# The low part of h1 subtracted by POOL in place of DVE, in an adjacency and expert-mixture kernel

## The edit

POOL, which only added the residual in the loop, now also does the 256 subtractions that make h1l, one per unit, each after DVE's cast of that unit; DVE goes straight from the cast to the weighting of z2. The tile's residual addition comes after its eighth subtraction, and the one for tile 0, with the wait for the mixed bias, after the sixth subtraction of tile 0.

```diff
@@ block.gpsimd
-            pool.wait_ge(s_bo, 1)
-            residual(0, 0)
+            def split1_lo(t, e):
+
+                pool.wait_ge(s_h1h, unit(t, e) + 1)
+                nc.gpsimd.tensor_tensor(h1l[:, e % 2], z1[:], h1h[:, e % 2].bitcast(F32),
+                                        ALU.subtract).then_inc(s_h1l, 1)
 
             def tile(t, half, par):
+                for e in range(E):
+                    split1_lo(t, e)
+                    if is_first(t) and e == 5:
+                        pool.wait_ge(s_bo, 1)
+                        residual(0, 0)
                 if not is_last(t):
                     residual(t + 1, 1 - par)
 
@@ block.vector, split1
                 nc.vector.tensor_copy(h1h[:, e % 2], z1[:]).then_inc(s_h1h, 1)
-                dve.wait_ge(s_h1h, i + 1)
-                nc.vector.tensor_tensor(h1l[:, e % 2], z1[:], h1h[:, e % 2].bitcast(F32),
-                                        ALU.subtract).then_inc(s_h1l, 1)
```

## The program it belongs to

```python
x = x + gnn(layernorm(x), adj, ...)
# then x = x + ffn(layernorm(x), ...):
feat = jnp.mean(x, axis=0)
w = softmax(feat @ Wr + br)
h = einsum('bfd,edh->bfeh', x, W1) + b1
h = relu(bn(h, g1, be1, m1, v1))           # h1
h = einsum('bfeh,ehk->bfek', h, W2) + b2
h = relu(bn(h, g2, be2, m2, v2))           # h2
y = einsum('bfeh,ehd->bfed', h, Wo) + bo
return einsum('bfed,fe->bfd', y, w)
```

## The kernel as it stood

| | before |
|---|---|
| time, median of 3 runs | 2498.47 us (2491.35 to 2500.14) |
| span of the profiled execution | 2497.7 us; the time of that execution is not listed apart from the three above |
| PE busy | 2464.2 us, 99% of the span |
| PE weight loads | 2001.2 us, 80% |
| DVE busy | 1729.5 us, 69% |
| ACT busy | 1156.9 us, 46% |
| POOL busy | 326.7 us, 13% |
| chain that ended last | PE 87%, DVE 1%, POOL 1% |
| mean granted TensorE clock | 0.985 of full speed |
| `L754` DVE subtraction of h1 (128x1024) | x256, 314.7 us, mean 1229 ns |
| `L452` POOL residual addition (128x1024) | x16 and x16, 46.5 and 46.0 us, mean 2909 and 2877 ns |

### Profiler output for the unedited kernel

How to read it: one execution, slowest core, us unless ns; L and a number is a source line. 1 busy time by engine, 2 the same in 40 slices (tenths; PEclk the granted TensorE clock), 3 DMA queues, 4 the chain that set the end, 5 groups by cost and what they waited for, 6 DMA issues and landing times.

```text
span 2497.7 us, 31847 instructions
## 1 busy us (share of the span) xinstructions
PE 2464.2 (99%) x11166; PEld 2001.2 (80%) x11166; DVE 1729.5 (69%) x2170; ACT 1156.9 (46%) x1695; POOL 326.7 (13%) x354
## 2 busy tenths in 40 slices
PE   8999999999999999999999999999999999999998
PEld 6666668888888888888888888888888888888887
DVE  6999976666666666666666666666666666666665
ACT  5767754444444444444444444444444444444443
POOL 5777640000000000000000000000000000000000
PEclk9888989999999999999999999999999999999999
DMA  3433410000000000000000000000000000000000
GB/s 109 135 118 122 138 44 18 5 14 17 17 17 17 17 17 17 17 17 17 17 17 8 8 17 17 17 17 17 17 17 17 17 17 17 17 17 4 13 17 17
DMA packets 50621, 74.19 MB, mean 30 GB/s; under 512 B 2930, under 2 KB 42402, under 8 KB 50594
## 3 DMA queue, kind: packets, MB, share of 16 engines
q1 hardware_dynamic: 50290, 73.57, 8.8%
q10 hardware_dynamic: 304, 0.27, 0.0%
HBM read 40.28 MB, written 33.55 MB: 30 GB/s over the span
## 4 chain that ended last, share of the span: by engine, by line
PE 87%; DVE 1%; issue 1%; POOL 1%; ACT 0%; POOLq 0%; ACTq 0%; DVEq 0%
PE bank L933 28%; PE bank L926 28%; PE bank L928 28%; PE bank L919 1%; PE bank L861 1%; PE bank L874 0%; POOL rstd L403 0%; PE bank L910 0%; DVE bn L649 0%; ACT x_buf L545 0%; DVE t_buf L686 0%; DVE t_buf L674 0%; ACT t_buf L490 0%; PE bank L982 0%; POOL var_eps L400 0%
## 5 line engine op out<-in xcount | busy, mean ns | idle before, releaser
L573 ACT ACTIVATE z<-bank,bn_shift,bn_scale 128x512 f32<-128x512 f32 x1024 | 799.2, 781 | 1063.3 <-PE bank L933 1036.3
L762 DVE TENSOR_TENSOR z<-z,w_bcast 128x1024 f32<-128x1024 f32 x256 | 313.6, 1225 | 177.1 <-ACT z L573 177.1
L752 DVE CAST h1h<-z 128x1024 fp32r<-128x1024 f32 x256 | 179.0, 699 | 322.5 <-ACT z L573 322.5
L926 PE MATMUL bank<-h1h,w_hi 128*128 128x512 f32 x1024 | 399.0, 390 | 2.4 <-DVE h1h L752 2.4
L926 PE MATMUL bank<-h2h,w_hi 128*128 128x512 f32 x1024 | 398.5, 389 | 0.9 <-DVE h2h L767 0.9
L928 PE MATMUL bank<-h1h,w_lo 128*128 128x512 f32 x1024 | 398.8, 389 | 0.0
L928 PE MATMUL bank<-h2h,w_lo 128*128 128x512 f32 x1024 | 398.4, 389 | 0.0
L769 DVE TENSOR_TENSOR h2l<-z,h2h 128x1024 fp32r<-128x1024 f32 x256 | 378.3, 1478 | 8.7
L754 DVE TENSOR_TENSOR h1l<-z,h1h 128x1024 fp32r<-128x1024 f32 x256 | 314.7, 1229 | 8.8
L933 PE MATMUL bank<-h1l,w_hi 128*128 128x512 f32 x1024 | 316.3, 390 | 1.0 <-DVE h1l L754 1.0
L933 PE MATMUL bank<-h2l,w_hi 128*128 128x512 f32 x1024 | 315.6, 389 | 0.1
(11 more groups left out here) (124 smaller groups left out, 2783.2 us busy)
## 6 DMA issues: line engine op xcount, KB each, us to landing
x_ring<-in_x_dram SPq DMA_DIRECT2D x32, 512.0 KB, 4.5
x_scratch<-x_buf SPq DMA_DIRECT2D x32, 512.0 KB, 3.1
x_even<-x_scratch SPq DMA_DIRECT2D x16, 512.0 KB, 3.2
x_odd<-x_scratch SPq DMA_DIRECT2D x16, 512.0 KB, 3.3
out_dram<-x_even SPq DMA_DIRECT2D x16, 512.0 KB, 3.0
out_dram<-x_odd SPq DMA_DIRECT2D x16, 512.0 KB, 3.0
w_raw<-in_L_ffn_W_dram SPq DMA_DIRECT2D x16, 256.0 KB, 4.5
w_raw<-in_L_ffn_Wo_dram SPq DMA_DIRECT2D x8, 256.0 KB, 4.7
```

Source lines behind the costliest of these rows:

```text
L573: nc.scalar.activation(z[:, c * R:(c + 1) * R], bank[:, 2 * layer + c, :], ACT.Relu, bias=bn_shift[:, layer, i:i + 1], scale=bn_scale[:, l ...
L752: nc.vector.tensor_copy(h1h[:, e % 2], z1[:]).then_inc(s_h1h, 1)
L762: nc.vector.tensor_tensor(z, z, w_bcast[:, e:e + 1, :].to_broadcast([P, KC * Q, N]), ALU.mult).then_inc(s_z2w, 1)
L926: nc.tensor.matmul(dst, w_at(w_hi, n, e, c, h), hi[:, rows], start=(first and c == 0), stop=False)
```

## Timing with the edit

About level: a run takes 0.17% more time than it did.

| | before | after |
|---|---|---|
| median | 2495.89 us (18 runs) | 2499.81 us (18 runs) |
| ratio to before | | 1.0017, 95% interval 1.0009 to 1.0025 |
| span of the profiled execution | 2497.7 us | 2497.0 us |
| DVE busy | 1729.5 us | 1484.9 us |
| POOL busy | 326.7 us | 952.0 us |

The loss is about 4.2 us (0.0017 x 2495.89; the medians differ by 3.9), 2.2 to 6.2 by the interval. The two profiled spans, 0.7 us apart the other way, do not show it: in the profile of after, phase A, which the change does not touch and whose last work runs to about 340 us, happened to be 5.4 us shorter (PE's first matmul on h1h starts at 334.01 us, before at 339.42; over all five traces of this document, one of each kernel, at 332.0 to 339.4). So the traces are compared by distances from such a mark.

A forecast was written before the change was run, and what follows sets the result against it. The prediction took the expert loop to be bound by TensorE (PE). It summed 2498.5 - 0 + 0, less 1 for DVE's relief at the start, to 2497.5 us, range 2490 to 2506.

The forecast's parts named there:

- PE would lose nothing in the running loop: Expert loop: PE waits for none of the 256 subtractions moved from DVE (315 us); PE loses 0.
- the allowance for the start of the loop: Start of the loop: 1 us either way allowed; the sum enters it as 1 us less.
- DVE's relief: Start of the loop: DVE, freed of subtractions, was to save 1 us of the total.
- forecast at 2.9 us: One subtraction on POOL: estimated at 2.9 us, the time of its residual addition over the same 128x1024.
- the forecast 2.3: Slack in us between POOL's end at about 1542.2 and ACT's next write of z1 at 1544.54.
- an addition or subtraction on DVE stands still while POOL works: Expert loop: z2's weighting would end at about 1543.4, not 1542.5; h2's cast slips 0.2 us, absorbed by the loop.
- The last unit of a tile was forecast to run 1.5 us over: Tile's last slot: POOL 5.8 us plus DVE 3.9, 9.7 against 8.2; the excess repaid in the next slot.
- The strongest way to slower: Blocked slots reach PE once per tile with 1.5 us: 31 tiles, 46 us, 2545 us; slower overall given 0.10.

## Afterwards

### Why the prediction was wrong: the loop as forecast, its start off by five microseconds

The main cause: the kernel became 0.17% slower (ratio 1.0017, 1.0009 to 1.0025, about 4.2 us) because the very first of the 256 subtractions had to queue on POOL behind the last work of phase A, and PE waited 5.25 us for it instead of 1.04. That is 4.2 of the 4.7 us by which the start of the loop grew in the traces. With only that one operation moved to POOL, and the other 255 on DVE, the ratio was 1.0021 (1.0011 to 1.0031) and the wait 5.24 us. With only that one left on DVE, and the other 255 on POOL, it was 1.0005 (0.9993 to 1.0016) and the wait 1.03 us.

- **That PE would lose nothing in the running loop was right.** From the second tile's transposes to the last transposes of y PE took 2106.30 us before and 2106.32 after, and it waits for nothing between 395 and 2400 us in either trace.
- **The step that failed was the allowance for the start of the loop, 1 us either way, entered in the sum as a gain of 1 us for DVE's relief; the traces show a loss of 4.7 us there.** It was worked out from no rows. PE's waits at the start already had one of 1.0 us for the first low part of h1, which says that a delay of that operation is PE's delay. And POOL's queue was to be read for the same moment: in the trace of before, DVE's first cast of h1 ends at 339.36 us and POOL's last work of phase A at 344.62, 5.3 us later. In the trace of after the cast ended at 333.96, and POOL needed 4.1 us more: the rest of the last weights' low part (to 335.10) and the four small operations that norm the last quad. The wait grew by 5.25 - 1.04 = 4.2 us, as much as the measured loss. With the first subtraction ahead of those four operations the wait was 3.23 us and the ratio 1.0010 (1.0001 to 1.0019).
- **That the time came near the forecast is in part luck.** The forecast of 2497.5 us is 2.3 below the measured 2499.81, but its base, the median of three runs, was 2498.47, and the median of 18 runs of the same kernel is 2495.89. Forecast was a change of -1 us, measured one of about +4.2.
- **The relief of DVE did come and was worth nothing.** DVE ended its last sum over the tokens earlier relative to its cast (3.43 us behind the cast's end after, 4.54 before), but PE's transposes of that sum stand behind its layer 2 of the first unit, which was waiting for POOL. Before the change, too, the sum was ready at 343.90 and PE came to it only at 345.22.
- **POOL's subtraction was forecast at 2.9 us and took 2.39.** The 2.9 came from a residual addition whose recorded time seems to hold a wait: DVE's cast was under way for the first 0.66 us of its 2.91. The first tile's residual addition in the same trace, which began at 371.95 with DVE idle, took 2.40. So ACT, which overwrites z1 next, came 2.8 us after POOL's end (1540.99 to 1543.81), not the forecast 2.3. The Trainium skill's "GPSIMD Engine Reference", section 3.1, gives a fp32 tensor_tensor add of 2048 elements as 1.96 times slower on GpSimd (POOL) than on DVE. The trace agrees, 2391 / 1229 = 1.95.
- **That an addition or subtraction on DVE stands still while POOL works was right, and too narrow.** The weighting of z2, ready at 1540.55, ended at 1542.08, 1.09 us after POOL's subtraction; that is the forecast blocking. But the cast stood still as well (0.69 to 2.35 us, ending 0.54 us after the residual addition), and POOL seems to wait for DVE likewise: the residual addition took 3.38 us, and the weighting ran until 1.13 us after its start. Nor was the blocking free everywhere: in the first tile the second low part of h1 on POOL stretched the weighting to 1.85 us, and PE lost 0.4 us there once (7.44 to 7.83 us between two of its marks; 7.41 with the first subtraction alone on POOL). The Trainium skill's "SBUF — State Buffer", section "Who interferes with whom", says that GpSimd and DVE share a port pair under an exclusive lock, that a DVE instruction with two SBUF inputs contends there with GpSimd's reads, and that beside a DVE instruction in a 2-port mode the second to issue blocks fully. The order in these rows agrees; ports and modes show in none.
- **The last unit of a tile was forecast to run 1.5 us over; it ran over by nothing** (next cast of h1 after 8.26 us, and after 8.25 in the same unit before the change). The forecast added 5.8 us for POOL's two operations and 3.9 for DVE's to 9.7. Free of DVE's share, POOL's took 2.39 and 2.25 us (3.38 less the 1.13 in which the weighting ran), which is about 1.2 of the 1.5 us.
- **The strongest way to slower named the wrong place:** blocked units that reach PE once per tile, 46 us. In the running loop they never reached PE; slower came from the start alone.

### What to carry to other kernels

When an operation is moved to an engine that has slack in the loop, read that engine's queue at the loop's first pass too: an engine that works in program order brings the tail of the phase before with it, and here one operation of 256, 4.1 us late, made nearly the whole difference. A wait of the critical engine that appears even once in the list of waits says that its producer had no slack there; here the 4.2 us added were paid in full. An operation's recorded time may contain waiting for a neighbour (2.91 us for the addition that took 2.40 with DVE idle), so take it where nothing else was running.

### What the runs showed that was not expected

- PE's clock fell with its waits: in the trace of after the granted clock was 1.00 from 330 to 335 us, then PE stood, and from 340 to 345 us it was 0.50, the 1.2 GHz level of the two, with matmuls recorded 0.63 us long instead of 0.39. But it fell to 0.59 before too, over 340 to 345 us, after 2.4 and 1.0 us of waiting, so it adds little to the difference here: from the first matmul on h1l to the logits' first matmul it was 7.68 us before and 7.75 after. In the run with the first subtraction back on DVE the matmuls that sum the last quad for the logits (16 of them) took 1.95 us against 2.73 before, with a granted clock of 1.00 (338 to 340 us) against 0.50 and 0.64 (346 to 347 and 347 to 348 us); there the way from the first matmul on h1l to the logits was 1.25 us shorter than before the change, for the same work. So one trace can differ from another by about a microsecond at this spot with the clock.
- A subtraction on DVE can be as slow as on POOL where the two overlap: the first one took 2.19 us before, as POOL's work on the last weights ran until 340.51, and 2.35 us on POOL.
